# Graph layer with a routed mixture of experts on one Trainium2 core: experts' numbers are loaded 16 at a time, and the experts' weights are sent by SyncE

**Profile.** How to read it: one execution, slowest core, us unless ns; L and a number is a source line. 1 busy time by engine, 2 the same in 40 slices (tenths; PEclk the granted TensorE clock), 3 DMA queues, 4 the chain that set the end, 5 groups by cost and what they waited for, 6 DMA issues and landing times.

```text
span 3708.7 us, 48709 instructions
## 1 busy us (share of the span) xinstructions
PE 1925.5 (52%) x8560; PEld 1599.7 (43%) x8561; DVE 2055.9 (55%) x4630; ACT 1941.0 (52%) x6577; POOL 1838.0 (50%) x1826
## 2 busy tenths in 40 slices
PE   3732362056555656555545455555554458358884
PEld 1321131045555545444434444444444447247663
DVE  8981788455555655445445444444454448674343
ACT  2542132166666766556546555555655558464441
POOL 0047588734444444543446666666666660054433
PEclk8965575555555555555555555555555555559997
DMA  8011112212222222222211111111111110434554
GB/s 265 10 35 39 41 36 55 52 40 57 59 49 55 58 55 49 56 60 57 53 30 24 24 25 24 23 24 24 24 24 24 23 25 1 120 96 149 157 162 141
DMA packets 162143, 215.76 MB, mean 58 GB/s; under 512 B 47363, under 2 KB 117307, under 8 KB 161794
## 3 DMA queue, kind: packets, MB, share of 16 engines
q0 software_dynamic: 60992, 82.75, 11.9%
q1 hardware_dynamic: 93712, 124.09, 11.0%
q10 hardware_dynamic: 7346, 7.92, 0.7%
HBM read 128.60 MB, written 79.49 MB: 56 GB/s over the span
## 4 chain that ended last, share of the span: by engine, by line
issue 29%; DVE 24%; another core or an unknown queue 20%; PE 15%; ACT 5%; DVEq 4%; ACTq 1%; POOL 1%; DMA 1%; SPq 0%; POOLq 0%
DVE ps L866 6%; PE ps L1236 4%; DVE big L890 4%; DVE arena L701 4%; DVE arena L702 4%; PE ps L1328 2%; PE ps L1312 2%; DVEq L511 2%; PE ps L1195 1%; ACT arena L1498 1%; DVEq L890 1%; DVEq L888 1%; DVE arena L879 1%; PE ps L1320 1%
## 5 line engine op out<-in xcount | busy, mean ns | idle before, releaser
L1667 POOL DMA_INDIRECT arena<-gather_table,arena x1612 | 1635.1, 1014 | 1425.5 <-DMA staged_rows<-arena 508.0
L1236 PE MATMUL ps<-arena 128*128 x4784 | 1129.3, 419 | 780.0 <-issue 386.5
L1236 PEld LDWEIGHTS ps<-arena 128*128 128x128 f32 x4784 | 1058.4, 328 | 861.7 <-issue 859.9
L1498 ACT ACTIVATE arena<-lane,arena 128x32 f32<-128x32 f32 x2392 | 569.5, 313 | 428.7 <-issue 265.6
L890 DVE TENSOR_TENSOR big<-ps,big 128x65 f32 x1196 | 261.6, 219 | 800.7 <-remote 586.7
L866 DVE TENSOR_TENSOR ps<-ps,arena 128x512 f32<-128x512 f32 x598 | 387.9, 695 | 382.3 <-remote 216.2
L1476 ACT ACTIVATE arena<-ps 128x1024 f32<-128x1024 f32 x299 | 304.6, 1019 | 260.7 <-DVE ps L874 137.8
L1226 PE MATMUL ps<-el,pick_w 48*128 x1196 | 207.0, 294 | 394.2 <-issue 342.5
L874 DVE TENSOR_TENSOR ps<-ps,arena 128x1024 f32<-128x1024 f32 x299 | 366.1, 1224 | 23.4 <-issue 13.5
L879 DVE TENSOR_TENSOR arena<-ps,arena 128x1024 f32<-128x1024 f32 x299 | 363.5, 1216 | 5.1 <-ACT ps L1477 5.0
L1487 ACT ACTIVATE arena<-arena 128x2 f32 x1196 | 263.4, 286 | 170.8 <-issue 147.4
(11 more groups left out here) (292 smaller groups left out, 1903.3 us busy)
## 6 DMA issues: line engine op xcount, KB each, us to landing
staged_rows<-arena SPq DMA_DIRECT2D x48, 552.0 KB
arena<-staged_rows SPq DMA_DIRECT2D x48, 552.0 KB, 4.3
arena<-gather_table,arena POOLq DMA_INDIRECT x1612
arena<-slot_rows SPq DMA_DIRECT2D x119, 128.0 KB
expert_rows<-arena SPq DMA_DIRECT2D x119, 128.0 KB
slot_rows<-ends_w SPq DMA_DIRECT2D x2, 4480.0 KB, 25.6
arena<-big SPq DMA_DIRECT2D x112, 56.9 KB
slot_rows<-ends_w SPq DMA_DIRECT2D x1, 6272.0 KB, 33.0
```

What stands on the lines that cost most here:

```text
L1236: ins = pe.matmul(ps[:, 6 + u % 2, i * AW:i * AW + AW], share_w[u % 4][:, (i * GT + c) * P:(i * GT + c + 1) * P], gat[:, bass.ds(place["ag ...
L1498: ins = act.activation(away[par][:, j, :], lane[:, 0:WN], ACT.Square, bias=loc[par][:, j:j + 1], scale=FAR)
L1667: pool.indirect_dma_start(rows, None, table_d, bass.IndirectOffsetOnAxis(ap=dst_x[:, t:t + 1], axis=0)).then_inc(s_gat[p % LAND], 16)
```

**Starting point.**

| | before |
|---|---|
| time, median of 3 runs | 3713.68 us (3708.83 to 3759.21) |
| time of the profiled execution | 3710.58 us |
| its span | 3708.7 us |
| busy: PE, PEld, DVE, ACT, POOL | 52%, 43%, 55%, 52%, 50% |
| granted clock of TensorE, mean | 0.577 |
| span until the last sums / stages until the first slot / experts' loop and end | about 3156 / 158 / 395 us |
| moved by DMA | 215.76 MB |

**Reference program.**

```python
xn = layernorm(x)                                  # x: 6250 nodes x 256, float32
x = x + gnn(xn, W, Wl, Wr, b, edges) + mix(xn, ...)  # 206,250 edges, 4 heads x 64; linear attention
x = x + moe(layernorm(x), router_w, w1, b1, w2, b2)

def gnn(h, W, Wl, Wr, b, (src, dst)):
    x = h @ W; e = exp(leaky_relu((x @ Wl.T)[src] + (x @ Wr.T)[dst], 0.2))
    w = e / segment_sum(e, src)[src]
    return elu(stack([segment_sum(w[:, hd:hd+1] * x[dst], src) for hd in range(4)]) + b)

def moe(tokens, ...):                              # 8 experts, 2 for each token
    rw, re = top_k(softmax(tokens @ router_w.T), 2); rw = rw / rw.sum(-1)
    out = tokens
    for e in range(8):
        y = gelu(tokens @ w1[e] + b1[e]) @ w2[e] + b2[e]     # w1[e], w2[e]: 256 x 256
        out = out + combine[:, e:e+1] * y                    # combine: 0 where e wasn't chosen
    return out
```

**Change tried.** The loop's registers are loaded for 16 slots at once instead of eight (on TensorE and on VectorE; TensorE also waits for the table of the part that the sixteenth slot lies in), and the 18 transfers of the experts' weights and biases are issued by SyncE behind the regrouping transfers of stages 0 and 1, no longer by ScalarE ahead of its first exponential.

```diff
-        expert = tail(-(-NSLOT // 8) * 8, I32)
+        expert = tail(-(-NSLOT // 16) * 16, I32)
...
         def experts_of(eng, j):
             return nc.values_load_multi_w_load_instructions(
-                expert[0:1, j:j + 8], engines=[eng.engine], min_val=0, max_val=NE - 1,
+                expert[0:1, j:j + 16], engines=[eng.engine], min_val=0, max_val=NE - 1,
...
@@ VectorE
                 if 1 <= s < NSLOT + 1:
-                    if (s - 1) % 8 == 0:
-                        named.update(zip(range(s - 1, s + 7), experts_of(dve, s - 1)))
+                    if (s - 1) % 16 == 0:
+                        named.update(zip(range(s - 1, s + 15), experts_of(dve, s - 1)))
                     add_b1(s - 1, named[s - 1])
@@ TensorE
                 if 1 <= s < NSLOT + 1:
-                    if (s - 1) % 8 == 0:
-                        named.update(zip(range(s - 1, s + 7), experts_of(pe, s - 1)))
+                    if (s - 1) % 16 == 0:
+                        pe.wait_ge(s_pd, seen[("experts", max(p for p in range(len(PARTS)) if SLOT0[p] < s + 15))])
+                        named.update(zip(range(s - 1, s + 15), experts_of(pe, s - 1)))
                     hidden(s - 1, named[s - 1])
@@ ScalarE
             act.wait_ge(s_agg, NG)
-            for e in range(NE):
-                act.dma_start(w1_s[:, e, :, :], w1[e].rearrange("(k p) f -> p k f", p=P)).then_inc(s_ew, 16)
-                act.dma_start(w2_s[:, e, :, :], w2[e].rearrange("(k p) f -> p k f", p=P)).then_inc(s_ew, 16)
-            for rows, d in ((b1_b, b1), (b2_b, b2)):
-                act.dma_start(rows.rearrange("p e f -> p (e f)"), d.rearrange("e f -> (e f)").partition_broadcast(P)).then_inc(s_ew, 16)
@@ SyncE
             sp.wait_ge(s_acc, NG * GI)
             for st in range(NS):
                 if st >= 2:
                     sp.wait_ge(s_pd, seen[("x2", st - 2)])
                 for q in range(QW):
                     for h in range(HD):
                         w0 = st * WST + q * TS
                         sp.dma_start(moved[st % 2][q * WN:(q + 1) * WN, h * TS * AW:(h + 1) * TS * AW],
                                      acc[h * WN:(h + 1) * WN, w0:w0 + TS, :].rearrange("p t c -> p (t c)")).then_inc(s_perm[st % 2], 16)
+                if st == 1:
+                    for e in range(NE):
+                        sp.dma_start(w1_s[:, e, :, :], w1[e].rearrange("(k p) f -> p k f", p=P)).then_inc(s_ew, 16)
+                        sp.dma_start(w2_s[:, e, :, :], w2[e].rearrange("(k p) f -> p k f", p=P)).then_inc(s_ew, 16)
+                    for rows, d in ((b1_b, b1), (b2_b, b2)):
+                        sp.dma_start(rows.rearrange("p e f -> p (e f)"), d.rearrange("e f -> (e f)").partition_broadcast(P)).then_inc(s_ew, 16)
```

**Effect.** New time over old: 1.0046, so close to no change.

The change made the kernel slower. Timed against the kernel before, 18 runs of each: 3720.88 us (3710.57 to 3734.72) against 3703.47 us (3693.05 to 3759.21), a ratio of 1.0046 with a 95% interval of 1.0032 to 1.006. That is some 17 us more.

A forecast was written before the change was run, and what follows sets the result against it. It took the first regrouping's landing, then mostly TensorE's pace in the experts' loop, as bounds: 3713.7 - 2 - 7 = 3704.7 us, lowered to 3702 us because the other two earlier runs lay lower; 8 times in 10 between 3689 and 3714 us.

The forecast's parts named there:

- A load of 16 values costs hardly more than one of eight: Experts' loop on TensorE: widening loads adds almost nothing to each, judged by 1.11 us for 16 numbers in the sums' loop.
- What a load costs TensorE: Experts' loop: each load idles TensorE 1.11 to 1.3 us; fifteen become eight, saving 8 to 9 us, taken as -7 us.
- The regroupings: After the sums: first lands 4 us earlier, third waits behind the weights and starts near 3206 us, not 3200.25; net -2 us.
- The starting time: Time of the whole kernel before the change, from which the forecast subtracted its savings: 3713.7 us.
- The two steps: The forecast's two savings: -2 us at the regrouping after the sums and -7 us from fewer register loads in the experts' loop.
- The strongest way to a slower kernel: Weights in SyncE's queue delay the third and fourth regroupings beyond ScalarE's slack, and slot waits swallow the saved loads: 3720 us.
- The chance of over 2% either way: Whole kernel: faster by over 2% given 0.01, slower by over 2% given 0.01, within 2% given 0.98.

**Why the prediction was wrong.**

The main cause: in the experts' loop, eight register loads of 4.41 us on TensorE took the place of fifteen of 2.28 us (medians). The loads' sum stayed nearly the same (37.0 against 35.8 us), less of it was hidden behind matmuls, and TensorE's clock fell behind the long gaps: its idle time ahead of the products behind the loads rose by 8 us and the busy time of its matmuls by 11 us, in a loop that took 18.6 us more. With this half of the change alone the kernel took 1.0043 times the time of before (1.0027 to 1.0059), and the whole change 1.0046. With the table of the experts' numbers begun 24 bytes further on, the changed kernel's loads took 1.33 us and the kernel 0.9951 times the time of before (0.9935 to 0.9967).

The loads of 16 numbers in the sums' loop of the kernel before (duration min/median/max in ns):

```profile
L511 PEldq TENSOR_LOAD <-wide_w x225: 5/1105/2447, 699.5 to 3141.0; - x113
```

- **"A load of 16 values costs hardly more than one of eight"** is the step that failed, and its error turned the sign. I had taken it from the loads of 16 numbers in the sums' loop, 1.11 us each. The same trace held the row that contradicted it: the experts' loads fetched half as many values and took 2.28 us, twice as long. By that a value costs 0.28 us here and 0.07 us there, and for a load of 16 from this table that gives 4.5 us, an estimate that I did not make; it took 4.41 us. I had borrowed a price from another table without asking why the cheaper load was the longer.
- **What a load costs TensorE.** The prediction took 1.11 us of idle time for each load, and 7 us for the seven fewer. The 1.11 us was right for a load of 2.3 us in the steady part, as the rest hid behind matmuls in hand. It isn't a price of each load, but what is left of its duration after 1.1 to 1.2 us. For the long loads 2.7 to 4.9 us was left. The idle time ahead of the first product of a slot rose from 19.6 to 27.7 us over the loop, where it was to fall by 7. With four values in a load and 30 loads, the table in its old place, it was 5.7 us, and the kernel took 0.9981 times the time of before (0.9966 to 0.9996).
- **The clock** was not in the sum. Behind one gap of 3.44 us the granted clock fell from 2.4 to 1.2 GHz for about 3.4 us, and four matmuls that take 1.03 us took 2.02. Over the loop 1472 matmul records made TensorE busy for 297.5 us instead of 286.1, 11 us more for the same work. This part varies: with the wide loads alone it was 292.4 us in the one trace, and with the weights alone moved, and loads of eight, 290.9 us. So the two parts of the loss, 8 us of idle time and 11 us of slower work, are read from one pair of traces, and the second is good to some 5 us.
- **The regroupings** (SyncE's transfers of the sums, with the weights now behind the first two) came out nearly as told. The first was to land 4 us earlier and did so by 4.5 us; the third was to wait behind the weights and did (7.21 us), but VectorE began on it 2.7 us later and not 6. Net 2 us were forecast. The trace has 1.2 us, which is less than the stretch varies (with the weights in their old place it was 157.3 and 159.6 us in two traces), and with the weights alone moved the ratio was 0.9994 (0.9974 to 1.0015), nothing measurable.
- **The starting time.** The sum started from 3713.68 us, the median of three runs; over 18 runs the kernel before takes 3703.47 us. The two steps summed to a change of -9 us and +17 us came, so the miss in the change is 26 us, where the two times, 3702 and 3720.88 us, lie 19 us apart.
- **The strongest way to a slower kernel** was named wrongly: the weights ahead of the later regroupings. Its time, 3720 us, was met by luck, through the loads. The chance of over 2% either way was rightly small.

The Trainium skill's page "Runtime: NRT & Kernel Launch" says under "Instruction fetch mechanics" that a register load costs about 200 ns a register even in bulk; it speaks of loads from HBM at launch. An estimate from it for 16 registers is 3.2 us. The loads of this kernel from the table in its old place, 0.27 to 0.29 us a value, come near it, and a price for each register would have warned of the outcome. The loads from the table begun 24 bytes further on, 1.33 us for 16 values, do not agree with it: the measurement decides, and here the price depends on where in the partition the values lie.

**What to carry to other kernels.**

A register load in a loop is priced from its own row: its duration at its own width and place. Where a load of fewer values takes longer than one of more elsewhere in the same trace, look at the byte address first: here 24 bytes of padding took a load of 16 values from 4.41 to 1.33 us and were worth 1% of the kernel against the same code without them. Making stalls fewer but longer loses twice when part of each hides behind queued work: the hidden part is per stall, and a long gap can take TensorE's clock down.

**What the runs showed of the hardware that I had not expected.**

- The duration of a register load depends on where its values lie. From addresses 8 bytes above a multiple of 32 it took 2.28 us for 8 values and 4.41 us for 16, and from the same table 1.15 us for 4 (these began 8 or 24 bytes above a multiple of 32): medians on TensorE, about 0.27 us for each more. From multiples of 64 it took 1.33 us for 16, and in the sums' loop, from 32 bytes above a multiple of 64, 1.11 us for 16. The shift of the table is shown to do it; by what mechanism isn't.
- Of a load on TensorE 1.1 to 1.2 us in the mean passed while matmuls in hand were worked off, whether it took 1.15, 2.28 or 4.41 us.
- An idle gap of TensorE of 3.44 us, in a stretch at 2.4 GHz, was followed by about 3.4 us at 1.2 GHz. Leaving out the first load of each kernel, which met the clock at 1.2 GHz, such a fall followed all seven gaps of 2.7 to 4.9 us behind the loads of the changed kernel, and five of the seven of 2.8 to 5.1 us with the wide loads alone. In the kernel before it followed the one gap of 3.18 us behind a load, and none of the gaps of 1.0 to 2.0 us.
